# Reordering the slot jobs of a state-space block on four engines, with early x transposes and norm scaling on GpSimd

## The chip, the cores and the metric

The kernel runs on one core of a Trainium2 chip. The metric is the device time of one execution in microseconds (us), lower is better. The engines of the core are TensorE (PE), VectorE (DVE), ScalarE (ACT), GpSimd (POOL) and SyncE (SP, which here only issues DMAs). Each has its own instruction stream, and they meet through semaphores.

## The reference, cut to what matters

The input is 16 sequences of 256 tokens with 256 features. Two sandwich layers follow each other:

```
x = x + layernorm(mamba(layernorm(x)))
x = x + layernorm(experts(layernorm(x)))
```

`mamba` projects each token to x (256), B and C (32 heads with 64 states each, so 2048 columns each), z (256) and a decay per head; convolves x, B and C over 4 taps; applies SiLU; mixes tokens per head, in chunks of 128 tokens, as `Y_diag = (C B^T * L) X` inside a chunk and `Y_off` from the state that the chunk before leaves; multiplies by `silu(z)`, normalises by the root mean square and projects back with `W_out`. `experts` is a choice between two feed-forward nets by a gate. The change touches the first layer alone.

## The kernel before, in words

**Passes and slots.** The mamba block runs `PAIRS = 8` passes of `one_pass(i)`, each for two sequences (512 tokens). A pass has 32 slots. In slot `n` a 128-row tile of B or C is projected; slots 0 and 1 project a tile of x too, so a pass has 34 projections. All engines' streams are written by hand as loops over the same slots. The heads of a pass are mixed `LAG = 11` slots after their tiles, so heads 21 to 31 of a pass, and the jobs named with a trailing "-", run in the first 11 slots of the next pass.

**The ring of a projection.** `project` (L477) makes six matmuls into one of two banks `p_proj`. ACT's `newest_tap` (L755, instruction L775) writes the last tap, and DVE's `taps` (L1149, instruction L1158) adds the other three, named 2, 1, 0. `project` of a tile waits for tap 0 of the tile two before, which used the same bank. On DVE, slot `n` is tap 0 of the tile before, tap 2 of its own, `mix` (L1161, L1164) of one head, tap 1.

**A head.** PE's `decay_exponents` (L534, L547) writes `p_d`, one bank for all heads; ACT's `decays` (L809, L813) takes its exponential; POOL's `causal` (L940, L945) masks it; PE's `scores` (L551, L561) makes C B^T for two heads; DVE's `mix` multiplies the two; PE's `mix_quad` (L566, L577) multiplies four heads with x into `p_y`. `LEAD` (L99) says how many slots ahead of its mix a head's decay is made.

**Small jobs.** All else that PE computes goes through two more banks, `p_t`, taken in turn: the job two places later in the list `JOBS` must wait (`wait_bank`, L300) until the engine named by `taker` (L86) has read the bank. The jobs are ZA (z and decay columns, L492, read by DVE L1108), CST and CSK (cumulative sums, L501 and L508, matmuls L505 and L511; CST needs DVE's `sp` L1121, made from ACT's `softplus` L800 of DVE's `abs_a` L1111), BT (B transposed, L591 and L598, copied to `b_tok` by ACT L816), ST, SX, YO (state of a chunk, its transpose, its output: L613, L622, L637; read by ACT into `st_x`, by DVE into `states` L1146, by DVE into `y_off` L1175), XT (x transposed, copied to `x_pad`), EC (L522), YH, YT, OP (the output's transposes and projection; DVE L1189, L1088 and L1090, L1200) and XH (the next pass's input, split into `xh_hi`, `xh_lo` by `take_norm` L1092). ST of an octet of heads uses `x_dec`, which POOL's `x_decayed` makes from `x_pad`.

**Order in a slot, before.** On PE, `project` is called with a function that is run between its two halves: ST and SX stand there, in the middle of a projection. Then come scores, YO, decay exponents, the quad, BT and the rest (`attend`, L679). ACT runs newest tap, the SiLU of pairs of tiles (`silu_pairs` L778, in slots 1 and 2 of every eight), `softplus` in slot 3, the decays, and then the copies of jobs. Many jobs are taken in the slot in which PE makes them, and the next job that needs the result, or the bank, stands in the same slot or early in the next. DVE's `norm_out` (L1216) and `norm_apply` (L1074) scale four blocks of 128x256 each in a pass.

The queue of SP holds the DMAs of a pass in order: next input, `cs_parts` store, `d_stat` and `d_mov` loads, residual load, x1 store.

The lines on which much turns are these of DVE's and PE's loops:

```python
taps(i, m - 1, 0)
taps(i, m, 2)
if n and now:
    mix(*now)
if n == 4:
    softplus_sum(i)
taps(i, m, 1)
```

Of the kernel before, what the change touches and what calls it, by code (L numbers as in the profile page):

```python
# [12 lines left out]
P = 128  # L13
# [28 lines left out]
def za_blocks(n):  # L42

    return {0: (0, 1), 1: (2,), 2: (3,)}.get(n, ())


def slot_jobs(n, first):
    jobs = []
    g = n - LAG
    q, u = (g % SLOTS) // QH, g % QH  # L50
    tag = "-" if g < 0 else ""
    live = g >= 0 or not first
    if u == 3 and live:
        jobs.append(f"ST{q}{tag}")
    if u == 4 and live:
        jobs.append(f"SX{q}{tag}")
    if u == 5 and live:
        jobs.append(f"YO{q}{tag}")
    jobs += [f"ZA{c}" for c in za_blocks(n)]
    if g in (0, HALF):  # L60
        jobs.append(f"XT{g // HALF}")
    if g == HALF + 1:
        jobs.append("YH0")
    if g == 1 and not first:
        jobs.append("YH1-")
    if u in (0, 1) and live:
        jobs.append(f"BT{q}{u}{tag}")
    if g in (2, HALF + 2):
        jobs.append(f"EC{g // HALF}")
    if n in (4, 5):  # L70
        jobs.append("CST" if n == 4 else "CSK")
    if not first and n in OUT_JOBS:
        jobs.append(OUT_JOBS[n])
    if n == SLOTS - 1:
        jobs += ["XH0+", "XH1+"]
    return jobs


OUT_JOBS = {14: "YT0-", 16: "OP0-", 17: "YT1-", 18: "OP1-"}
JOBS = {first: sum((slot_jobs(n, first) for n in range(SLOTS)), []) for first in (True, False)}  # L80
TAIL_JOBS = ["YO2-", "BT30-", "BT31-", "ST3-", "SX3-", "YO3-", "YH1-", "YT0-", "OP0-", "YT1-", "OP1-", "XE0", "XE1"]
# [4 lines left out]
def taker(name):  # L86

    return "act" if name[:2] in ("BT", "XT", "ST", "EC") or name == "CSK" else "dve"
# [6 lines left out]
assert JOBS_EACH % 2 == 0  # L95
# [3 lines left out]
LEAD = [3, 2, 2, 2, 2, 2, 2, 2]  # L99
# [65 lines left out]
def mamba_block(nc, w_hi, w_lo, u_in, xh_hi, xh_lo, w_up, w_down, u, w_tiles, w_za, z_bias, conv_w, conv_b, d_skip, rms_w, w_out, mats, pick, marks, cs_dram, x1_dram):  # L165


    with ExitStack() as ctx:
# [34 lines left out]
        y_half = sb("y_half", [P, TOK])  # L203
        cs_rest = y_half[0:HEADS, :]
# [123 lines left out]

        def tile_of(n):

            return n % (2 * QT)
# [25 lines left out]
        def _(sp_):  # L357
# [88 lines left out]
            sp_.wait_ge(s_tfull, job("YO2-", PAIRS) + 1)  # L446
# [11 lines left out]
        def _(pe):  # L458
# [18 lines left out]
            def project(i, m, between=lambda: None):  # L477
# [47 lines left out]

            def x_transposes(i, x):
                if x == 0:
                    pe.wait_ge(s_xsilu, i + 1)
# [73 lines left out]
            def chunk_states(i, q, body, tag):  # L602
# [3 lines left out]
                pe.wait_ge(s_xdec, i * 4 + 2 * (q // 2) + 2)  # L606
# [18 lines left out]
            def y_from_state(i, q, body, tag):  # L625

                t = open_job(f"YO{q}{tag}", body)
                if q == 2:
                    wait_taken(pe, "SX2", body - 1)
                else:  # L630
                    wait_taken(pe, f"SX{q}{tag}", body)
# [30 lines left out]
            def some_states(n, i, when, tail=False):  # L662

                now = None if tail and n >= LAG else heads_at(n, i)
                if now:
                    ii, g = now
                    q, u = g // QH, g % QH
                    tag = "-" if n - LAG < 0 else ""
                    if u == 3 and when == "projecting":
                        chunk_states(ii, q, i, tag)  # L670
                    if u == 4 and when == "projecting":
                        state_transposes(ii, q, i, tag)
                    if u == 5 and when == "scored":
                        y_from_state(ii, q, i, tag)

            def ahead_of(n, i, tail=False):
                return [(ii, g) for ii, g in decay_heads(n, i) if not tail or ii != i]

            def attend(n, i, tail=False):  # L679

                ahead = ahead_of(n, i, tail)
                if n == 0 or tail:
                    for ii, g in ahead[:-1]:
                        decay_exponents(ii, g)
                now = None if tail and n >= LAG else heads_at(n, i)
                if now:
                    ii, g = now
                    q, u = g // QH, g % QH
                    tag = "-" if n - LAG < 0 else ""
                    if g % 2 == 0:  # L690
                        scores(ii, g)
                some_states(n, i, "scored", tail)
                for ii, g in ahead[-1:]:
                    decay_exponents(ii, g)
                behind = heads_at(n - 1, i)
                if behind and behind[1] % QUAD == QUAD - 1:
                    mix_quad(behind[0], behind[1] // QUAD)
                if n in (LAG, LAG + HALF) and not tail:
                    x_transposes(i, (n - LAG) // HALF)
                if n == LAG + HALF + 1 and not tail:  # L700
                    y_half_transposes(i, 0, i, "")
                if n == LAG + 1 and i != 0:
                    y_half_transposes(i - 1, 1, i, "-")
                if now:
                    if u in (0, 1):
                        b_transposes(ii, q, u, i, tag)
# [1073 lines left out]
```

## Time and profile before

| what | value |
|---|---|
| median of 3 runs | 1462.65 us (1462.13 to 1467.27) |
| the profiled execution | 1464.08 us, span 1462.3 us |
| busy share PE, DVE, ACT, POOL | 82%, 73%, 53%, 28% |
| mean granted TensorE clock | 0.936 of full speed |
| mamba block, expert block | about 1227 us, about 235 us |

The span is the time from the first to the last instruction; the 1.8 us that the execution takes beyond it lie around it. Busy time of PE is of matmuls, whose ends are modelled. The granted clock has two levels, 1.2 and 2.4 GHz; 1.00 is all at 2.4 GHz, 0.5 all at 1.2 GHz.

### The profile page before, as it was taken

What the parts mean: (1) busy time and instruction counts of PE and PEld (TensorE: products, weight loads), DVE (VectorE), ACT (ScalarE), POOL (GpSimd) and SP (SyncE); (2) the same over time, 40 slices, a digit from 0 to 9 for tenths busy, and PEclk for the clock granted to TensorE, in tenths of its full rate; (3) what the DMA queues carried; (4) which work ended last, traced back from release to release, by engine and by line L of the source; (5) the groups of instructions that cost most, each with busy time, mean ns of one, the idle gap of its engine ahead of it and who ended that gap; (6) DMA issues with size and microseconds to landing.
All of it is one profiled execution on the core that took longest, in us unless ns stands there. A gap on an engine that the chain in (4) does not pass through costs nothing. (4 is left out here: it accounts for less than half of the span.)

```text
span 1462.3 us, 26405 instructions
## 1 busy us (share of the span) xinstructions
PE 1198.5 (82%) x10296; PEld 922.3 (63%) x10296; DVE 1063.6 (73%) x1991; ACT 780.7 (53%) x1150; POOL 408.1 (28%) x489
## 2 busy tenths in 40 slices
PE   3688879878987788788878887888888865999995
PEld 2466656565656565556655655665666544899995
DVE  6768767976887688778876887688668843566754
ACT  2555556555655565556555655565556541445552
POOL 2022112311231123112311231123112320476775
PEclk8989999999999999999999999999899966899998
DMA  6000000100010000000100010001000021021211
GB/s 206 7 2 3 15 8 16 31 1 9 16 30 1 8 16 31 1 8 16 31 0 9 16 31 1 7 16 31 0 8 17 17 87 52 15 87 44 67 50 44
DMA packets 33708, 38.65 MB, mean 26 GB/s; under 512 B 2708, under 2 KB 32180, under 8 KB 33072
## 3 DMA queue, kind: packets, MB, share of 16 engines
q1 hardware_dynamic: 33152, 35.92, 8.0%
q0 software_dynamic: 432, 1.05, 0.4%
q8 instruction: 82, 1.34, 0.4%
q14 instruction: 42, 0.34, 0.1%
HBM read 28.83 MB, written 9.18 MB: 26 GB/s over the span
## 5 line engine op out<-in xcount | busy, mean ns | idle before, releaser
L1158 DVE SCALAR_TENSOR_TENSOR bc<-p_proj,cw,bc 128x510 f32<-128x510 f32 (+2 forms) x768 | 566.0, 741 | 203.8 <-ACT bc L775 197.1
L945 POOL TENSOR_SCALAR_AFFINE_SELECT decay<-decay 128x512 f32<-128x512 f32 x256 | 163.1, 637 | 893.9 <-ACT decay L813 893.9
L775 ACT ACTIVATE bc<-p_proj,cb,cw 128x512 f32<-128x512 f32 x256 | 198.4, 775 | 328.5 <-PE p_proj L462 328.4
L462 PE MATMUL p_proj<-xh_hi,w_hi 128*128 128x512 f32 x544 | 255.3, 469 | 47.1 <-DVE bc L1158 32.5
L462 PE MATMUL p_proj<-xh_lo,w_hi 128*128 128x512 f32 x544 | 223.4, 411 | 0.0
L462 PE MATMUL p_proj<-xh_hi,w_lo 128*128 128x512 f32 x544 | 222.7, 409 | 0.0
L813 ACT ACTIVATE decay<-p_d 128x512 f32<-128x512 f32 x256 | 152.3, 595 | 92.7 <-PE p_d L547 92.1
L1164 DVE TENSOR_TENSOR decay<-p_g,decay 128x512 f32<-128x512 f32 x256 | 174.2, 681 | 17.4 <-PE p_g L561 14.8
L561 PEld LDWEIGHTS p_g<-bc 64*128 64x128 f32 x2048 | 128.6, 191 | 68.0 <-issue 37.4
L561 PE MATMUL p_g<-bc 64*128 64x128 f32 x2048 | 152.4, 289 | 21.9 <-DVE decay L1164 21.0
L462 PEld LDWEIGHTS p_proj<-xh_hi,w_hi 128*128 128x128 f32 x544 | 109.3, 201 | 90.8 <-DVE bc L1158 43.9
L547 PE MATMUL p_d<-d_mov,d_stat 46*128 46x128 bf16 x1024 | 103.4, 223 | 49.0 <-ACT decay L813 46.6
L547 PEld LDWEIGHTS p_d<-d_mov,d_stat 46*128 46x128 bf16 x1024 | 64.4, 96 | 102.8 <-ACT decay L813 60.6
L784 ACT ACTIVATE bc<-bc 128x1024 f32<-128x1024 f32 x128 | 127.8, 1047 | 0.4
L462 PEld LDWEIGHTS p_proj<-xh_hi,w_lo 128*128 128x128 f32 x544 | 108.3, 199 | 26.1
L462 PEld LDWEIGHTS p_proj<-xh_lo,w_hi 128*128 128x128 f32 x544 | 110.0, 202 | 11.4
L1661 DVE TENSOR_TENSOR h_lo<-hid,h_hi 128x512 fp32r<-128x512 f32 x64 | 48.7, 763 | 45.7 <-ACT h_hi L1553 45.6
L577 PE MATMUL p_y<-decay,x_pad 128*32 128x128 f32 x2048 | 78.5, 301 | 3.9 <-DVE decay L1164 3.9
L1462 PE MATMUL p_dn<-w_hi,h_hi 128*128 128x256 f32 x256 | 73.2, 286 | 0.0
L1462 PE MATMUL p_dn<-w_hi,h_lo 128*128 128x256 f32 x256 | 72.6, 284 | 0.0
L1462 PE MATMUL p_dn<-w_lo,h_hi 128*128 128x256 f32 x256 | 72.4, 283 | 0.0
L577 PEld LDWEIGHTS p_y<-decay,x_pad 128*32 128x32 f32 x2048 | 58.5, 119 | 12.2 <-DVE decay L1164 4.1
(156 smaller groups left out, 1954.1 us busy)
## 6 DMA issues: line engine op xcount, KB each, us to landing
x_in<-u SPq DMA_DIRECT2D x9, 512.0 KB, 3.8
bc<-w_tiles SPq DMA_DIRECT2D x4, 1088.0 KB, 11.9
z_raw<-u SPq DMA_DIRECT2D x8, 512.0 KB, 4.0
x_dram<-u_norm SPq DMA_DIRECT2D x8, 512.0 KB, 3.0
x_in<-x_dram SPq DMA_DIRECT2D x8, 512.0 KB, 4.3
x_res<-x_dram SPq DMA_DIRECT2D x8, 512.0 KB, 4.7
out<-y SPq DMA_DIRECT2D x8, 512.0 KB, 3.0
d_mov<-cs_dram SPq DMA_DIRECT2D x64, 12.0 KB
```

Source lines behind the costliest of these rows:

```text
L462: r = nc.tensor.matmul(out, x, y, start=(k == 0 and m == 0), stop=(last and m == 2))
L547: r = nc.tensor.matmul(p_d[:, c * P:(c + 1) * P], d_stat[rows, q, c * P:(c + 1) * P], d_mov[rows, q % 2, k // 2, c * P:(c + 1) * P], start ...
L561: r = nc.tensor.matmul(p_g[e][:, c * P:(c + 1) * P], bc[rows, tb, c * P:(c + 1) * P], bc[rows, tb + 1, c * P:(c + 1) * P], start=True, sto ...
L577: r = nc.tensor.matmul(p_y[32 * k:32 * (k + 1), c * P:(c + 1) * P], x_pad[:, at:at + 32], decay[:, (QUAD * t + k) % NL, c * P:(c + 1) * P] ...
L775: nc.scalar.activation(dst, p_proj[m % 2][:], ACT.Identity, bias=cb[:, m:m + 1], scale=cw[:, m, TAPS - 1:TAPS]).then_inc(s_tap3, 1)
L784: nc.scalar.activation(v, v, ACT.Silu).then_inc(s_silu, 1)
L813: nc.scalar.activation(decay[:, g % NL], p_d[:], ACT.Exp).then_inc(s_exp, 1)
L945: pool.affine_select(out=v, in_=v, compare_op=ALU.is_ge, fill=0.0, base=0, pattern=[[0, NBC], [1, P]], channel_multiplier=-1).then_inc(s_m ...
L1158: nc.vector.scalar_tensor_tensor(out=d3[:, :, shift:], in0=src[:, :, :SEQ - shift], scalar=cw[:, m, w:w + 1], in1=d3[:, :, shift:], op0=AL ...
L1164: nc.vector.tensor_tensor(decay[:, g % NL], p_g[g % 2][:], decay[:, g % NL], ALU.mult).then_inc(s_m, 1)
L1462: r = nc.tensor.matmul(out_, x, y, start=(first and m == 0), stop=(last and m == 2))
L1661: nc.vector.tensor_tensor(h_lo[:, m], hid[:, m % 2], h_hi[:, m].bitcast(F32), ALU.subtract).then_inc(f_hlo, 1)
```

## The change

Every engine's slot loop is written anew. What it does:

- **Jobs.** The order of the list changes, and a job made by PE in slot `n` is read by ACT or DVE at the start of slot `n+1`, ahead of the newest tap (ACT) or of tap 0 of the tile before (DVE). Its user on PE stands a slot later again. For each octet of heads the run is BT, BT, ST, SX, YO in five slots that follow each other, from slot `NEXT = 10`. ZA is spread as 1, 2, 1 over slots 0 to 2 instead of 2, 1, 1. OP stands two slots after its YT.
- **PE.** `project` has no jobs in its middle. In a slot: the quad, the projection, the decay exponents but the last, scores, the last decay exponents, then jobs. The first projection of a pass waits for each half of the split input by itself. XH is made at the start of slot 31.
- **ACT.** In a slot: the last decay of the slot before, job copies, newest tap, other decays, SiLU, softplus.
- **DVE.** Reads of jobs first. `abs_a` moves from slot 2 to slot 3, behind tap 1; `softplus_sum` stays in slot 4 but moves behind tap 1; both cumulative-sum reads stand at the start of slot 5. The last tap 0 of a pass moves into slot 0 of the next; `take_norm` moves ahead of slot 31's tap 2.
- **x early.** A new job XD (four transposes) is copied by ACT to `x_early`, which shares the memory of `y_half`. `x_decayed` uses it once per pass for both halves; XT moves from slots 11 and 27 to 14 and 30.
- **POOL.** `norm_out` and `norm_apply` move from DVE to POOL (eight 128x256 instructions a pass), with the residual add, the powers and the x1 store two to three slots later or as they follow. `x_skipped` is made in two slots.
- `LEAD`'s last entry goes from 2 to 3, so no decays fall between the two SiLU slots of an octet, as before.

```diff
-LEAD = [3, 2, 2, 2, 2, 2, 2, 2]
+LEAD = [3, 2, 2, 2, 2, 2, 2, 3]
...
-            def project(i, m, between=lambda: None):
+            def project(i, m):
...
-                if m == 0:
-                    pe.wait_ge(s_tdone["dve"], taken_before("dve", i))
                 for k in range(KT):
-                    if k:
-                        between()
+                    if m == 0:
+                        pe.wait_ge(s_tdone["dve"], taken_before("dve", i) + k + 1 - KT)
...
+            def early_transposes(i):
+                t = open_job("XD", i)
+                pe.wait_ge(s_xsilu, i + 1)
+                for x in range(XT):
+                    for b in range(2):
+                        r = nc.tensor.transpose(t[:, (2 * x + b) * P:(2 * x + b + 1) * P], xT[:, x, 2 * b * P:(2 * b + 1) * P], ident)
+                r.then_inc(s_tfull, 1)
...
                 for n in range(SLOTS):
-                    if n == 0:
-                        attend(n, i)
+                    quad = quad_at(n, i)
+                    if quad:
+                        mix_quad(*quad)
+                    if n == SLOTS - 1:
+                        norm_transposes(i + 1, i)
                     if n < XT:
                         project(i, 2 * n)
-                    if n:
-                        for ii, g in ahead_of(n, i)[:-1]:
-                            decay_exponents(ii, g)
-                    project(i, seq(n), lambda: some_states(n, i, "projecting"))
-                    for c in za_blocks(n):
-                        project_za(i, c)
-                    if n:
-                        attend(n, i)
+                    project(i, seq(n))
+                    heads_and_octets(n, i)
...
ACT:
+                    for head in last_heads(n, i):
+                        decays(*head)
+                    take_octet(n, i)
+                    if n == NEXT + 1:
+                        take_early_x(i)
...
                     newest_tap(i, seq(n), n)
+                    for head in early_heads(n, i):
+                        decays(*head)
...
                     if n == 3:
                         softplus(i)
-                    for head in decay_heads(n, i) if n else []:
-                        decays(*head)
-                    take_b(n, i)
...
POOL:
+            def norm_out(i, h):
+                pool.wait_ge(s_ln2pow, i + 1)
+                pool.sem_inc(s_held, 1)
+                for c in (2 * h, 2 * h + 1):
+                    pool.tensor_scalar(o_sb[:, c], o_sb[:, c], mv2[:, c, 0:1], rstd2[:, c:c + 1],
+                                       ALU.subtract, ALU.mult).then_inc(s_xn2, 1)
...
DVE:
+                    takes(n, i)
...
                     taps(i, m - 1, 0)
+                    if n == SLOTS - 1:
+                        mix(*now)
+                        take_norm(i)
                     taps(i, m, 2)
-                    if n and now:
+                    if 0 < n < SLOTS - 1 and now:
                         mix(*now)
+                    taps(i, m, 1)
+                    if n == 3:
+                        abs_a(i)
                     if n == 4:
                         softplus_sum(i)
-                    taps(i, m, 1)
-                    if n == 0:
-                        slot_jobs_done(n, i)
-                    for c in za_blocks(n):
-                        take_za(i, c)
-                    if n == 2:
-                        abs_a(i)
```

## Rows read from the trace of the kernel before

**Rows 1.** Line L789, one per pass: duration in ns, first and last start.

```profile
L789 ACT ACTIVATE xT<-xT x8: 1042/1042/1045, 68.0 to 1076.1; 128x1024 f32<-128x1024 f32 x8
```

**Rows 2.** Windows: us, busy PE, PEld, DVE, ACT, POOL, granted clock, DMA, GB/s.

```profile
601.50:746.00 144.50, 120.67 (x1115) 89.31 (x1114) 113.28 (x203) 83.16 (x122) 32.25 (x45) 0.96 0.05 14
```

**Rows 3.** Waits of PE in one pass, 601.2 to 745.7: total us, times, longest.

```profile
PE p_d L547 <- ACT decay L813: 5.3, 6, 1.2
PE p_proj L462 <- DVE bc L1158: 3.5, 4, 1.2
PE p_t L462 <- DVE y_off L1175: 2.9, 1, 2.9
PE p_g L561 <- DVE decay L1164: 2.5, 3, 1.9
PE p_t L598 <- ACT b_tok L816: 2.0, 2, 1.0
PE p_t L462 <- DVE yT_lo L1090: 1.6, 1, 1.6
PE p_t L622 <- ACT st_x L816: 1.4, 3, 0.7
PE p_t L505 <- DVE sp L1121: 1.4, 1, 1.4
PE p_t L511 <- ACT b_tok L816: 1.2, 1, 1.2
PE p_t L637 <- DVE xh_lo L1090: 1.1, 1, 1.1
```

**Rows 4.** Windows of three stretches of that pass, columns as in rows 2.

```profile
594.70:604.00 9.30, 6.39 (x27) 5.06 (x27) 6.52 (x13) 1.71 (x3) 0.73 (x1) 0.82 0.01 2
640.50:652.00 11.50, 7.78 (x72) 6.08 (x72) 6.56 (x10) 8.32 (x11) 1.27 (x2) 0.85 0.00 0
677.00:683.00 6.00, 5.71 (x38) 5.02 (x38) 4.33 (x9) 5.71 (x7) 0.64 (x1) 0.72 0.32 91
```

**Rows 5.** Timeline of ACT, slots 3 and 4: start, us, instruction.

```profile
611.86 0.77 ACT L775 ACTIVATE bc<-p_proj,cb,cw 128x512 f32<-128x512 f32 x1
612.52 0.31 ACT L803 ACTIVATE a_abs<-a_abs 128x128 f32<-128x128 f32 x1
...
616.25 0.78 ACT L775 ACTIVATE bc<-p_proj,cb,cw 128x512 f32<-128x512 f32 x1
617.39 0.61 ACT L816 ACTIVATE b_tok<-p_t 128x512 f32<-128x512 f32 x1
```

**Rows 6.** Timeline of DVE, slots 3 and 4.

```profile
612.66 0.75 DVE L1158 SCALAR_TENSOR_TENSOR bc<-p_proj,cw,bc 128x510 f32<-128x510 f32 x1 [1.06 <-ACT bc L775]
613.33 0.68 DVE L1164 TENSOR_TENSOR decay<-p_g,decay 128x512 f32<-128x512 f32 x1
613.93 1.51 DVE L1158 SCALAR_TENSOR_TENSOR bc<-p_proj,cw,bc 128x508 f32<-128x508 f32 x2
618.33 0.28 DVE L1121 SCALAR_TENSOR_TENSOR sp<-a_log,a_abs 128x128 f32<-128x128 f32 x1
```

**Rows 7.** Lines of POOL and DVE: groups, count, busy us, mean ns, idle before.

```profile
L1580 POOL TENSOR_SCALAR bias<-bd,first_wins 128x256 f32<-128x256 f32 x32 | 31.0, 968 | 2.1 <-DVE second_wins L1657 2.1
L977 POOL TENSOR_SCALAR xd<-xT,dch 128x512 f32<-128x512 f32 x16 | 24.9, 1570 | 0.0
L1219 DVE TENSOR_SCALAR u_norm<-u_norm,mv,rstd 128x256 f32<-128x256 f32 x4 | 1.5, 405 | 0.0
```

**Rows 8.** Timeline of DVE at the end of the mamba block.

```profile
1220.35 1.38 DVE L1219 TENSOR_SCALAR u_norm<-u_norm,mv,rstd 128x256 f32<-128x256 f32 x4 [1.13 <-POOL rstd L950]
```

**Rows 9.** Timeline of PE, transposes of x and the CST job.

```profile
613.35 0.66 PE L598 MATMUL p_t<-mats_sb,bc 128*128 128x128 f32 x4
613.76 0.48 PE L462 MATMUL p_proj<-xh_hi,w_hi 128*128 128x512 f32 x1
618.75 1.03 PE L505 MATMUL p_t<-mats_sb,sp 128*32 128x128 f32 x8 [1.35 <-DVE sp L1121]
```

More of the change, by code:

```diff
@@ L327, in decay_heads, with early_heads, late_heads, last_heads @@
             return found
+        def early_heads(n, i):
+            return [head for head in decay_heads(n, i)[:-1] if head[0] < PAIRS]
+        def late_heads(n, i):
+            return [head for head in decay_heads(n, i)[-1:] if head[0] < PAIRS]
+        def last_heads(n, i):
+            return late_heads(n - 1, i) if n else late_heads(SLOTS - 1, i - 1) if i else []
+        def quad_at(n, i):
+            t = (n - LAG - QUAD - 1) // QUAD
+            if n % QUAD or (i == 0 and t < 0) or (i == PAIRS and t >= 0):
+                return None
+            return (i, t) if t >= 0 else (i - 1, t + NQUAD)
+        def octet(n, i):
+            if not 0 <= n < SLOTS:
+                return None, None, None, None
+            q, v, tag = octet_of(n)
+            if i == 0 and tag or i == PAIRS and not tag:
+                return None, None, None, None
+            return (i - 1 if tag else i), q, v, tag
         def tile_of(n):
@@ L676, in ahead_of @@
[L676 to L683, printed above, removed]
-                        decay_exponents(ii, g)
[L685 to L706, printed above, removed]
-                if n in (LAG + 2, LAG + HALF + 2) and not tail:
-                    off_exponents(i, (n - LAG) // HALF)
@@ L837, in take_off, with take_early_x @@
                 exp_out(e_off[:], t[:, 0:2 * P])
-            def take_states(n, i, tail=False):
-                now = heads_at(n, i)
-                if now and now[1] % QH == 3:
-                    q = now[1] // QH
-                    copy_out(st_x[:], take(f"ST{q}{'-' if n < LAG else ''}", i)[:, 0:2 * P])
+            def take_early_x(i):
+                t = take("XD", i)
+                act.wait_ge(s_parts, i * 3 + 3)
+                copy_out(x_early[:], t[:])
             def take_x(i, x):
@@ L851, in take_x, with take_octet @@
                     act.wait_ge(s_y, i * NQUAD + x * QPH)
[L852 removed]
                 copy_out(x_pad[:].rearrange("p (a w) -> p a w", w=32)[:, :, 0:HDIM],
                          t[:].rearrange("p (a d) -> p a d", d=HDIM))
[L856 to L861 removed]
+            def take_octet(n, i):
+                ii, q, v, tag = octet(n - 1, i)
+                if v in (0, 1):
+                    copy_out(b_tok[:, v], take(f"BT{q}{v}{tag}", i)[:])
+                if v == 2:
+                    copy_out(st_x[:], take(f"ST{q}{tag}", i)[:, 0:2 * P])
             def squares(i):
@@ L1020, in _ @@
             pow_of(rstd2[:], ve2[:], s_ln2pow, s_ln2, PAIRS * 9, PAIRS)
+            for h in range(2):
+                norm_out(PAIRS - 1, h)
             add_residual(PAIRS - 1)
@@ L1351, in _ @@
             out_variance(PAIRS - 1)
-            for h in range(2):
-                norm_out(PAIRS - 1, h)
             take_experts_norm()
```

321 lines of the change are left out of this document (164 added, 157 removed).

## The prediction

> **What bounds the kernel now.** I started from the line that runs once per pass, because the work repeats: it starts at 68.0 us in the first pass and at 1076.1 us in the eighth [rows 1], so a pass takes (1076.1 - 68.0)/7 = 144.0 us. Eight of them are four fifths of the time; the expert block that follows is not touched. The window of one pass [rows 2] shows that no engine is full: PE 120.7 of 144.5 us, DVE 113.3, ACT 83.2, POOL 32.3. The kernel is bound neither by one engine nor by memory (14 GB/s in that row), but by engines that wait for each other. PE has the most work, and its stream is in order, so I read next what PE waits for inside the pass [rows 3]. The sum of the ten rows is 22.9 us, nearly all of the 23.8 us that PE is idle. They fall into two kinds:
>
> - Small jobs. A bank of `p_t` or a copied operand comes too late, and the projection behind it in PE's stream is held up though its own operands are there: 2.9 (second ZA, bank still held by `y_off`), 2.0 and 1.2 (`b_tok`), 1.6 (OP behind the split of YT), 1.4 (`st_x`), 1.4 (CST behind `sp`), 1.1 (YO behind `xh_lo`). Sum 11.6 us.
> - Heads and taps. PE waits for ACT's exponential (5.3), DVE's taps (3.5) or mix (2.5): 11.3 us. Those stand where ACT or DVE is truly late, mostly around the SiLU slots.
>
> Last I looked at the granted clock. Three stretches of the pass are not at full speed [rows 4]: one around the pass boundary with the 2.9 us wait (0.82 over 9.3 us), one at slots 9 to 12 (0.85 over 11.5 us), one behind OP's 1.6 us wait (0.72 over 6.0 us). At a mean clock c a stretch of length T does T x c of full-speed work, so each loses (1 - c) x T: 1.7, 1.7 and 1.7 us.
>
> **The change, part by part, per pass.**
>
> *Waits that should go.* Reading a job one slot later, ahead of everything else on ACT and DVE, and using it a slot later still, gives a copy a whole projection (on PE) to finish behind. On that ground I take these as gone: 2.9 + 1.1 + 1.6 + 1.2 = 6.8 us [rows 3]. They belong to jobs that run only when there is a pass before, so seven passes have them. With them the stretches behind the 2.9 and the 1.6 us waits should stay at full clock: 1.7 + 1.7 = 3.4 us [rows 4]; the lower bound is 0, if other idle time keeps the clock down there. Sum 10.2 us in seven passes, 71.4 us.
>
> *Waits that are paid for elsewhere.* The `b_tok` and `st_x` waits, 2.0 + 1.4 us, should go too. But both `b_tok` copies now stand ahead of a newest tap on ACT instead of behind it. Right behind the two SiLU slots of an octet ACT is the late engine, and a copy takes 0.61 us [rows 5]: one there per octet is 4 x 0.6 = 2.4 us. The copy of XD stands in slot 11, behind such a pair, 0.6 us (a copy of the same size), and its four transposes take PE 613.76 - 613.35 = 0.4 us [rows 9]. 3.4 against 3.4: I count nothing. The bounds are +3.4 us (all copies on the path, waits back) and -3.4 us (all copies under other work).
>
> *The softplus chain, which grows.* This is the cost I find in the diff. `abs_a` moves from the end of slot 2 to the end of slot 3, behind tap 1. Before, ACT began the exponential 612.52 - 611.86 = 0.66 us after the start of slot 3's newest tap [rows 5]. Now it must wait for DVE: tap 2 starts 0.80 us after that newest tap, mix 0.67 later, tap 1 0.60 later, which takes 0.75, and `abs_a` some 0.3 (the length of `sp`) [rows 5, 6]: 3.1 us, so 2.4 us later. What is queued behind the waiting exponential on ACT is the logarithm, the next decay, `b_tok` and slot 4's newest tap, so DVE's slot 4 slips by all of it, and by 0.6 more for the copy. `softplus_sum` moves behind tap 1 of slot 4, 0.75 us. PE's CST waits for it, with all later projections behind it in order. It waits 1.4 us now [rows 3, 9]; I add 2.4 + 0.75 + 0.6 = 3.8 us. The lower bound is 0.75 (if ACT is not what holds PE), the upper one 5.3 (another 1.5 us for the pair of taps that `sp` then waits for). In the two slots PE has little else, so I charge the half-speed time behind it like the other stretches, 1.7 us [rows 4], between 0 and 3.4. Sum 5.5 us in eight passes, 44.0 us.
>
> *DVE to POOL.* DVE loses 8 x 0.405 = 3.2 us of scaling per pass [rows 7]. DVE idles 31 us of a pass, so I count no gain; the bounds are 0 and -3.2. POOL's nearest row is the expert block's scaling of 128x256 by a column, 0.97 us [rows 7]; half of the 128x512 row is 0.79, and two operations in place of one may double it, 1.94. So 6 to 16 us a pass, on an engine that idles 112 us [rows 2]. The masks queued behind each pair wait up to 2 to 4 us, and heads are masked about a slot ahead of their mix: hidden. At the end of the mamba block nothing hides it: DVE's 1.38 us [rows 8] becomes 4 x 0.97 = 3.9 us on POOL, ahead of the residual add and of the store on which the block's end waits: +2.5 us, between 1.8 and 6.4.
>
> By the rows a POOL scaling takes 2.4 times DVE's, 0.97 us against 0.405 [rows 7]. The Trainium skill (GPSIMD Engine Reference, Engine selection) puts elementwise work on VectorE, but calls GpSimd about twice as slow for two-input operations only and near line rate for one input. By that the scaling, which has one tensor input, would take near DVE's time, the end would cost nothing more and the sum would be 1435; no run here shows that rate.
>
> *DMAs.* No DMA is added. The x1 store is issued a few slots later, and `d_mov` of the fourth octet is queued behind it on SP; that load is needed only in the next pass's slot 0. The residual load follows `silu_z`, one slot later, and is used eight slots on. I count nothing. If slots 24 to 31 shrank much, POOL's scaling would wait for the store next.
>
> *Sum.* -71.4 + 44.0 + 2.5 = -24.9 us. The profiled execution took 1464.08 us, 1.8 beyond its span and 1.4 above the median of the runs, so it would be 1439 and the median 1462.65 - 24.9 = 1438.
>
> **The rivals.** (A difference of under 0.5%, about 7 us, is what a measurement of this kernel can't tell from no change.)
>
> *A, larger gain.* If the copies hide fully (-3.4), half of the head and tap waits go too because PE no longer arrives in bursts (-5.6 of 11.3), and slots 9 to 12 stay at full clock (-1.7), a pass is 10.7 us shorter still: 1438 - 8 x 10.7 = 1352 at the extreme, about 1395 at half of that. For it speaks that DVE and PE both have 20% or more to spare in every pass; against it that ACT is full in the SiLU slots whatever the order, and that the copies now stand there.
>
> *B, the wait only moves.* PE's projections run into DVE's taps instead of the banks: the 3.5 us row takes over what the others lose. With only half of the 71.4 us kept, 44.0 + 2.5 - 35.7 gives 1473; without the chain's clock term (8 x 1.7), 1460. Around 1463.
>
> *C, slower: the softplus chain decides.* Its place is slots 3 to 5: DVE's `abs_a`, ACT's exponential and logarithm, DVE's sum, PE's CST, then both cumulative-sum reads ahead of slot 4's tap 0. At its upper bounds, 5.3 + 3.4 us, it costs 69.6 us in eight passes; with the copies on the path half of the time (+1.7, 13.6) and the end 2.5, that is 85.7 against 71.4: 1477. It decides from the point where CST waits 24.9/8 = 3.1 us longer than I forecast, so about 1.4 + 3.8 + 3.1 = 8.3 us in place of 1.4.
>
> *D, it doesn't do what it says.* `p_t` has still two banks; if two jobs in a slot (ZA, YT with BT, XT with YO) still collide, the rows of small jobs come back under other names. Then 1462, within B's reach; it shares B's chance.
>
> **How the numbers follow.** My forecast, 1415 to 1455, has 0.47; A (below 1415) 0.17; B and D (1455 to 1470) 0.13; C (above 1470) 0.23. The range 1395 to 1477 leaves out the lower part of A and the far part of C, under 0.2 together; for the forecast alone, 1415 to 1455. Faster by over 0.5% is the forecast and A, 0.64; the same 0.13; slower 0.23.
>
> **What would show it.** In the profile after, ZA's wait for `y_off`, OP's for `yT_lo`, YO's for `xh_lo` and CSK's for `b_tok` should be gone from PE's waits, and the row of `p_t` L505 (CST) behind `sp` should have grown to some 5 us per pass, with a new wait of ACT for `abs_a` of about 2 us. The clock should be 1.00 at the pass boundary and behind OP, and lower in slots 4 to 6. POOL's scaling should be near 1 us and nobody should wait for it but the end. The pass should be near 141 us. A pass under 136 us or over 144, or a CST wait under 2 us, would show my sum wrong; so would masks that make DVE's mix wait for POOL.

## The result and the profile after

The changed kernel takes 1416.25 us (median of 4 runs, 1414.5 to 1418.8), the kernel before in the same series 1462.39 (1461.6 to 1467.3). The ratio is 0.968, with a 95% interval of 0.965 to 0.971. It is faster by 46 us; the forecast was 25 us, and the result lies 1 us inside the fast end of its range, 1415 to 1455. The profiled execution of after took 1416.54 us and has a span of 1414.8, so the spans differ by 1462.3 - 1414.8 = 47.5 us. The profile says where they lie.

The line of the newest tap runs first at the start of the first pass and last at the end of the eighth, so its first and last start cut the span into passes, end of the block, and expert block. Here is that line in the view of lines (duration in ns, then first and last start), before and after:

```profile
L775 ACT ACTIVATE bc<-p_proj,cb,cw x256: 758/777/781, 30.2 to 1162.5; 128x512 f32<-128x512 f32 x128
```

```profile
L789 ACT ACTIVATE bc<-p_proj,cb,cw x256: 757/778/796, 29.3 to 1126.8; 128x512 f32<-128x512 f32 x128
```

and the first matmul of the expert block in the timeline of PE, before and after:

```profile
1227.79 0.79 PE L1462 MATMUL p_up<-xh_hi,w_hi 128*128 128x512 f32 x1 [9.72 <-DVEq L1716]
```

```profile
1188.54 0.80 PE L1485 MATMUL p_up<-xh_hi,w_hi 128*128 128x512 f32 x1 [13.71 <-DVEq L1739]
```

| part of the span | before | after | change | forecast |
|---|---|---|---|---|
| to the last newest tap (eight passes) | 1162.5 | 1126.8 | -35.7 | -27.4 |
| from there to the expert block | 65.3 | 61.7 | -3.6 | +2.5 |
| expert block (no line of it changed) | 234.5 | 226.3 | -8.2 | 0 |
| sum | 1462.3 | 1414.8 | -47.5 | -24.9 |

The passes in steady state (third to seventh) take 140.0 us, where they took 144.5 on the mean of the same five. Those of before differ among themselves, 142.7 to 147.4; those of after are alike, 140.0 to 140.1. A window of one pass of each, before and after, with columns as in [rows 2]:

```profile
592.90:736.00 143.10, 119.27 (x1112) 88.16 (x1111) 112.30 (x201) 82.65 (x121) 32.25 (x45) 0.96 0.05 14
```

```profile
572.70:712.70 140.00, 120.35 (x1114) 88.43 (x1114) 109.40 (x194) 82.40 (x123) 41.63 (x53) 0.95 0.05 15
```

PE's waits in the pass of after, against [rows 3]:

```profile
PE p_d L581 <- ACT decay L827: 8.2, 9, 3.7
PE p_proj L491 <- DVE bc L1189: 4.1, 5, 1.7
PE p_t L532 <- DVE sp L1152: 1.8, 1, 1.8
PE p_g L595 <- DVE decay L1195: 1.5, 3, 0.5
PE p_t L503 <- DVE y_off L1206: 1.2, 1, 1.2
PE p_proj L491 <- DVE xh_lo L1121: 1.0, 2, 0.7
PE p_t L632 <- ACT bc L798: 0.8, 2, 0.6
```

ZA's wait for `y_off`, OP's for `yT_lo`, YO's for `xh_lo`, and the waits for `b_tok` and `st_x` are gone: 2.9 + 1.6 + 1.1 + 3.2 + 1.4 of [rows 3]. What came instead: 1.2 us for `y_off` and 1.0 for `xh_lo`, now ahead of the next pass's input, and a wait of 3.7 us for a decay that had no like before (the longest was 1.2). PE's idle time, window less busy, went from 23.8 us (143.10 - 119.27) to 19.65, but its busy time did not fall: the clock is 0.95 where it was 0.96. On the mean of the five passes idle time went from 24.0 to 19.6 us and busy time from 120.5 to 120.4, so all of the 4.5 us is waiting that went.

The 3.7 us stand in slots 3 to 5, in the chain that the forecast feared. This is the timeline of after from slot 3's newest tap on, as in [rows 5, 6]: start, us, instruction.

```profile
590.54 0.78 ACT L789 ACTIVATE bc<-p_proj,cb,cw 128x512 f32<-128x512 f32 x1
...
593.27 0.28 DVE L1144 SCALAR_TENSOR_TENSOR a_abs<-a_log 128x128 f32<-128x128 f32 x1
593.59 0.31 ACT L817 ACTIVATE a_abs<-a_abs 128x128 f32<-128x128 f32 x1 [2.27 <-DVE a_abs L1144]
595.21 0.31 ACT L820 ACTIVATE a_abs<-a_abs 128x128 f32<-128x128 f32 x1
596.83 0.60 ACT L827 ACTIVATE decay<-p_d 128x512 f32<-128x512 f32 x1
597.32 0.59 ACT L830 ACTIVATE b_tok<-p_t 128x512 f32<-128x512 f32 x1
597.48 0.60 PE L581 MATMUL p_d<-d_mov,d_stat 46*128 46x128 bf16 x4 [3.68 <-ACT decay L827]
597.80 0.78 ACT L789 ACTIVATE bc<-p_proj,cb,cw 128x512 f32<-128x512 f32 x1
599.88 0.74 DVE L1189 SCALAR_TENSOR_TENSOR bc<-p_proj,cw,bc 128x508 f32<-128x508 f32 x1
600.53 0.28 DVE L1152 SCALAR_TENSOR_TENSOR sp<-a_log,a_abs 128x128 f32<-128x128 f32 x1
600.96 1.89 PE L532 MATMUL p_t<-mats_sb,sp 128*32 128x128 f32 x8 [1.82 <-DVE sp L1152]
602.78 0.80 PE L491 MATMUL p_proj<-xh_hi,w_hi 128*128 128x512 f32 x1
```

ACT waits 2.27 us for `abs_a`; between the exponential and the logarithm, and again behind it, ACT loads a table (1.28 us each in this timeline); the decay behind the logarithm is late; the exponents of the next heads, which share its bank, hold PE for 3.7 us; and `sp`, whose input is ready at 595.52 (the logarithm's end), starts at 600.53, behind slot 4's two taps. The eight matmuls of CST then take 1.89 us where they took 1.03 [rows 9], at the lower clock. Three windows of 6 us over that stretch:

```profile
590.70:596.70 6.00, 3.10 (x42) 2.12 (x41) 2.85 (x5) 3.69 (x5) 0.26 (x1) 0.99 0.00 0
596.70:602.70 6.00, 3.40 (x28) 2.24 (x28) 2.20 (x4) 2.74 (x6) 1.27 (x2) 0.50 0.01 3
602.70:608.70 6.00, 6.00 (x35) 4.70 (x35) 5.08 (x8) 1.60 (x3) 0.31 (x1) 0.65 0.08 18
```

PE is busy for half of the first two windows, the clock falls to 0.50 (1.2 GHz), and the third window, in which PE has work all the time, begins at that clock. By the starts of the newest taps (means of five passes), two intervals at this place grew, from 4.40 to 7.26 and from 6.26 to 8.03 us: 4.6 us lost in a pass. All others together are 9.1 us shorter.

### The profile page after: what moved, and what is told of

Read it like the earlier page. It is cut to its first block and busy times, and to the rows that moved or that the text cites. A ratio compares the mean times of both kernels' runs of the same rounds, so it can differ in the third digit from the quotient of the medians.

```text
span 1414.8 us, 26508 instructions
## 1 busy us (share of the span) xinstructions
PE 1186.7 (84%) x10328; PEld 912.0 (64%) x10328; DVE 1039.0 (73%) x1927; ACT 779.3 (55%) x1158; POOL 483.1 (34%) x553
## 5 line engine op out<-in xcount | busy, mean ns | idle before, releaser
L789 ACT ACTIVATE bc<-p_proj,cb,cw 128x512 f32<-128x512 f32 x256 | 199.0, 777 | 361.1 <-PE p_proj L491 360.5
L491 PE MATMUL p_proj<-xh_hi,w_hi 128*128 128x512 f32 x544 | 248.7, 457 | 55.7 <-DVE bc L1189 34.2
L595 PE MATMUL p_g<-bc 64*128 64x128 f32 x2048 | 155.8, 290 | 16.9 <-DVE decay L1195 16.6
L595 PEld LDWEIGHTS p_g<-bc 64*128 64x128 f32 x2048 | 132.0, 194 | 54.3 <-issue 48.4
L581 PE MATMUL p_d<-d_mov,d_stat 46*128 46x128 bf16 x1024 | 102.3, 221 | 61.7 <-ACT decay L827 61.6
L581 PEld LDWEIGHTS p_d<-d_mov,d_stat 46*128 46x128 bf16 x1024 | 60.8, 95 | 130.9 <-ACT decay L827 77.0
L611 PE MATMUL p_y<-decay,x_pad 128*32 128x128 f32 x2048 | 75.1, 291 | 2.7 <-DVE decay L1195 2.7
L1485 PE MATMUL p_up<-xh_hi,w_hi 128*128 128x512 f32 x128 | 54.0, 422 | 13.7 <-DVEq L1739 13.7
```

The lines of the kernel that those rows point to most:

```text
L491: r = nc.tensor.matmul(out, x, y, start=(k == 0 and m == 0), stop=(last and m == 2))
L581: r = nc.tensor.matmul(p_d[:, c * P:(c + 1) * P], d_stat[rows, q, c * P:(c + 1) * P], d_mov[rows, q % 2, k // 2, c * P:(c + 1) * P], start ...
L595: r = nc.tensor.matmul(p_g[e][:, c * P:(c + 1) * P], bc[rows, tb, c * P:(c + 1) * P], bc[rows, tb + 1, c * P:(c + 1) * P], start=True, sto ...
L611: r = nc.tensor.matmul(p_y[32 * k:32 * (k + 1), c * P:(c + 1) * P], x_pad[:, at:at + 32], decay[:, (QUAD * t + k) % NL, c * P:(c + 1) * P] ...
L789: nc.scalar.activation(dst, p_proj[m % 2][:], ACT.Identity, bias=cb[:, m:m + 1], scale=cw[:, m, TAPS - 1:TAPS]).then_inc(s_tap3, 1)
L1485: r = nc.tensor.matmul(out_, x, y, start=(first and m == 0), stop=(last and m == 2))
```

## The experiments

Times are medians; each series has its own runs of the kernel before, whose medians lie between 1462 and 1468 us, so a difference between kernels of two series is uncertain by some us. For each kernel the change of a steady pass is from the mean of the same five passes.

**Undoing the softplus chain.** The chain was the cost that the forecast saw. Is it what holds PE there, or does it only name the place?

```diff
                     takes(n, i)
+                    if n == 3:
+                        abs_a(i)
+                    if n == 4:
+                        softplus_sum(i)
                     m = seq(n)
...
                     taps(i, m, 1)
-                    if n == 3:
-                        abs_a(i)
-                    if n == 4:
-                        softplus_sum(i)
```

> The changed kernel (1416 us), with one thing moved: DVE's abs_a (slot 3) and softplus_sum (slot 4) stand at the start of their slots, behind the reads of jobs and ahead of tap 0, in place of behind tap 1. Theory (the softplus chain holds PE in slots 3 to 5 by itself): ACT's 2.3 us wait for abs_a, PE's 3.7 us wait for a decay in slot 4 and its 1.8 us wait for sp go, the tiles of slots 5 and 6, which come 7.3 and 8.0 us behind the ones before them, come after 4.4 to 6.3 us again, 4 to 5 us less per pass, and the half-speed stretch behind CST (0.63) goes with them: 8 x 4 to 5 = 32 to 40 us, with the clock up to 45, so 1370 to 1385. Rival (the loss there is the price of work that was moved into these slots, and only changes its place): ACT or DVE holds the same slots with another name, the passes stay near 140.0 us, 1410 to 1418.

Measured: 1368.29 us (1366.6 to 1369.5), 0.933 of before (0.929 to 0.937). A pass takes 133.4 us, 6.65 less than after. The two intervals that had grown lose 7.0 us, the next two gain 0.7, and one at slot 19 loses 0.4. The theory held, with a time just under its range, and the version beats both kernels. Window and largest waits of one pass:

```profile
553.90:687.30 133.40, 116.98 (x1114) 86.21 (x1114) 109.08 (x194) 82.22 (x122) 41.58 (x53) 0.99 0.05 15
```

```profile
PE p_d L581 <- ACT decay L827: 5.8, 9, 1.8
PE p_proj L491 <- DVE bc L1189: 4.7, 6, 1.7
PE p_g L595 <- DVE decay L1195: 1.5, 3, 0.5
```

Of the 6.6 us between this window and after's, idle time is 3.2 (19.65 against 16.42), the other 3.4 is PE's busy time (120.35 against 116.98), for nearly the same matmuls: the clock. So half of what the chain cost was not waiting.

**Which of the two.** Each edit alone:

> The changed kernel, with abs_a alone at the start of its slot; softplus_sum stays behind tap 1 of slot 4. Both moved gave 1368 us, 48 us less. Theory (ACT's wait for abs_a is the larger part, since it also holds the logarithm, a decay, a copy and the newest tap of slot 4): ACT's 2.3 us wait and PE's 3.7 us wait for a decay shrink, 8 x 2.3 us of idle time = 18 us, with the clock behind it up to 40, so 1375 to 1398. Rival (the sum behind tap 1 is what holds CST, whatever ACT does): 0 to 6 us, 1410 to 1416.

> The changed kernel, with softplus_sum alone at the start of slot 4, ahead of tap 0, and abs_a behind tap 1 of slot 3 as in the change. Theory (abs_a holds ACT, and the sum only adds the tap ahead of it): the sum comes some 1 us earlier at most, PE's 1.8 us wait for sp shrinks to 0.3 to 1.0 and the decay's 3.7 us wait stays: 8 x 0.75 = 6 us, up to 14 with clock, 1402 to 1410. Second possibility: the sum, now ahead of tap 0 and waiting for the late logarithm, holds the taps, and nothing is gained or a little is lost, 1416 to 1425. Rival (the sum is what holds): 1370 to 1395.

Measured: 1394.5 us (1391.3 to 1398.6) with `abs_a` early, 1391.8 (1389.5 to 1393.8) with the sum early; -3.46 and -3.72 us a pass, together 7.2, against 6.65 for both at once. The first is as expected. The second is not: I had charged the sum's place at 0.75 us, and it is worth as much as `abs_a`'s; the time lies where the rival put it. With the sum early `sp` follows the logarithm at once, though ACT's wait stays:

```profile
583.61 0.31 ACT L817 ACTIVATE a_abs<-a_abs 128x128 f32<-128x128 f32 x1 [2.27 <-DVE a_abs L1144]
585.23 0.31 ACT L820 ACTIVATE a_abs<-a_abs 128x128 f32<-128x128 f32 x1
585.57 0.29 DVE L1152 SCALAR_TENSOR_TENSOR sp<-a_log,a_abs 128x128 f32<-128x128 f32 x1 [2.00 <-ACT a_abs L820]
```

Behind tap 1 it had to wait for slot 4's newest tap too, which stands behind a decay and a copy on ACT: 5.0 us from the logarithm's end to `sp` in the timeline of after, 0.03 here.

**The chain in the kernel before.** The same move, made alone in the old order:

```diff
                         mix(*now)
+                    taps(i, m, 1)
+                    if n == 3:
+                        abs_a(i)
                     if n == 4:
                         softplus_sum(i)
-                    taps(i, m, 1)
...
-                    if n == 2:
-                        abs_a(i)
```

> The kernel before (1462 us), with abs_a moved from the end of slot 2 to behind tap 1 of slot 3 and softplus_sum behind tap 1 of slot 4, as the change does, and nothing else. Theory (the chain costs by itself what the forecast charged it, 5.5 us a pass, or what undoing it gave in the changed kernel, 6 us): 8 x 5.5 to 6 = 44 to 48 us, 1500 to 1515. Rival (in the old order something else is late in the same slots and covers part of it): 1462 to 1480.

Measured: 1499.4 us (1495.4 to 1501.9), 1.024 of before (1.016 to 1.031), +35 us by the medians. A steady pass takes 5.6 us longer, where the forecast charged 5.5. The medians lie just under the expected 1500. In the profiled execution the passes took 46.7 us more, but the end 2.7 and the expert block 6.3 us less, which the edit doesn't touch; and the executions of the kernel before spread over 1451 to 1471 in these series. Its waits show the same sign as after's, an ACT wait of 2.3 us for `abs_a` and one long wait of PE for a decay, while CST's wait hardly changes:

```profile
PE p_d L547 <- ACT decay L813: 7.7, 6, 3.4
...
PE p_t L505 <- DVE sp L1121: 1.6, 1, 1.6
```

**The bank at the pass boundary.** One line of the change in the kernel before:

```diff
-    return {0: (0, 1), 1: (2,), 2: (3,)}.get(n, ())
+    return {0: (0,), 1: (1, 2), 2: (3,)}.get(n, ())
```

> The kernel before (1462 us), with one thing of the change: the four ZA jobs are spread as 1, 2, 1 over slots 0 to 2 in place of 2, 1, 1. Theory (a held bank at the pass boundary costs the wait and the clock behind it): PE's 2.9 us wait for y_off goes and the granted clock of the boundary rises from 0.82 to 1.00, 2.9 + 1.7 = 4.6 us in seven passes, 32 us, so about 1430. Rival (the wait only moves to the next thing that is late there, a tap, an exponential or the second ZA of slot 1): 0 to 10 us, 1452 to 1462, with the clock of the boundary still below 0.9.

Measured: 1442.4 us (1441.6 to 1443.4), 0.9835 of before (0.979 to 0.988): -24 us by the medians and -21 by the profiled spans, between the two expectations. A steady pass is 3.4 us shorter, not 4.6, on the mean of five that differ: 142.9, 144.1, 138.5, 140.0 and 140.3. These are the windows of the second and third of them:

```profile
446.40:590.50 144.10, 120.77 (x1112) 88.28 (x1111) 112.38 (x201) 82.55 (x122) 32.14 (x45) 0.95 0.05 14
590.50:729.00 138.50, 115.41 (x1112) 84.38 (x1111) 112.15 (x201) 82.41 (x122) 32.13 (x45) 1.00 0.05 15
```

The wait for `y_off` is gone in every pass, but PE's idle time in the faster of the two is 23.1 us, only 0.7 less than before: the rival is right about the waits, of which 1.1 came back behind an x tile's tap, 1.2 behind other taps and 0.3 behind ZA's reading. On the mean of the five passes idle time is 1.1 us less and busy time 2.3, so two thirds of the gain are busy time, the clock's. What recurs is the boundary: the interval behind the first newest tap is 6.5 us in every pass, where it was 8.8 on the mean, and the clock is 1.00 there. In the faster pass the clock is 1.00 throughout, the three low stretches of [rows 4] gone though two of them were not touched; in the slower one stretches away from the boundary are low, and the pass takes what it took before. The kernel before varies in the same way (0.93 to 0.98 in its five passes), so that part of the gain is not shown to be the edit's.

**Copies ahead of the tap or behind it.** ACT's copies of jobs in the changed kernel, moved behind the newest tap:

```diff
-                    take_octet(n, i)
-                    if n == NEXT + 1:
-                        take_early_x(i)
...
                     newest_tap(i, seq(n), n)
+                    take_octet(n, i)
+                    if n == NEXT + 1:
+                        take_early_x(i)
```

> The changed kernel, with ACT's copies of jobs (two b_tok and one st_x an octet, one x_early a pass) behind the newest tap of their slot in place of ahead of it. Theory (a copy ahead of a newest tap delays the taps behind it, and its user on PE comes a slot later anyway): 0.6 us less in the slots where ACT is late, up to 4 x 0.6 + 0.6 = 3 us a pass, 1392 to 1410. Rival (the place ahead of the tap is what keeps banks of p_t free in time): the waits for b_tok and st_x come back, 2.0 + 1.4 us a pass and some clock behind them, 1435 to 1450. Third reading, that both places are covered: 1416 within 5 us.

Measured: 1447.5 us (1445.0 to 1448.6), 31 us slower than after, 3.35 us a pass. Of the 32 us between the profiled spans 6.8 lie in the expert block, of which more below. The rival holds. The waits come back:

```profile
PE p_t L648 <- ACT b_tok L830: 4.1, 4, 1.2
...
PE p_t L632 <- ACT b_tok L830: 1.5, 2, 0.8
```

So "read in the next slot" is worth nothing for these waits if it means a place behind that slot's newest tap: `b_tok` costs 5.6 us here, 3.2 in [rows 3]. The place ahead of the tap is what pays. A copy there does delay its tap (the intervals of slots 2 to 5 are 0.5 us shorter each with the copies behind), but that costs less than the banks.

**The scaling on POOL.** `norm_out` and `norm_apply` back on DVE, in the same slots and at the end, all else as after:

> The changed kernel, with norm_out and norm_apply (eight 128x256 scalings a pass, four at the end of the block) back on DVE in the same slots, all else as after. Theory (DVE is not what bounds slots 24 to 29, so the move to POOL is worth nothing inside a pass and costs at the end): passes the same within 0.3 us, the end of the block 4.83 - 1.4 = 3.4 us shorter, so about 1413. Rival (relief of DVE is where the gain of the late slots comes from): 8 x 0.405 = 3.2 us of DVE work lands on the path, 1 to 3 us a pass, 1416 - 3 + 7 to 21 = 1420 to 1434.

Measured: 1435.5 us (1428.9 to 1437.9), 19 us slower than after and just above the rival's range; the profiled one, the fastest of the four, has a span of 1427.1. The rival holds inside a pass: 142.1 us, 2.1 longer on the mean. Slots 25 to 31 lose 3.1 us (the newest tap of slot 26 comes 5.8 us behind that of slot 25 instead of 4.0); two of the five passes, at a clock of 0.96 where the other three have 0.94, win most of it back in slots 4, 5 and 19. The theory holds at the end: from the last newest tap to the expert block 57.75 us against 61.7. These are POOL's groups in after, with mean ns, against [rows 7]:

```profile
L1006 POOL TENSOR_SCALAR u_norm<-u_norm,mv,rstd 128x256 f32<-128x256 f32 x32 | 38.9, 1226 | 0.2 <-POOL rstd L962 0.2
L1015 POOL TENSOR_SCALAR u_norm<-x_in,mv,rstd 128x256 f32<-128x256 f32 x32 | 38.9, 1225 | 0.0
```

The timeline of POOL at the end of the block, after, against [rows 8]:

```profile
1177.28 4.83 POOL L1006 TENSOR_SCALAR u_norm<-u_norm,mv,rstd 128x256 f32<-128x256 f32 x4 [0.21 <-POOL rstd L962]
1182.19 2.34 POOL L967 TENSOR_TENSOR u_norm<-u_norm,z_raw 128x1024 f32<-128x1024 f32 x1
```

And DVE's group in the experiment:

```profile
L1230 DVE TENSOR_SCALAR u_norm<-u_norm,mv,rstd 128x256 f32<-128x256 f32 x32 | 11.6, 410 | 1.1 <-POOL rstd L962 1.1
```

Three times DVE's duration, and still right for the passes, since POOL has the room there; wrong for the four at the end, where the residual add waits for all 4.83 us.

**OP one slot after YT.** In the changed kernel the list has `15: YT0, 16: OP0, 18: YT1, 19: OP1` in place of 15, 17, 18, 20, and DVE reads OP in slots 17 and 20.

> The changed kernel (1416 us), with the output projections OP one slot behind their YT in place of two, and read by DVE one slot earlier. Theory (the second slot is what removed PE's 1.6 us wait for yT_lo, and the clock of 0.72 behind it): 1.6 to 3.3 us in seven passes come back, 11 to 23 us, 1427 to 1440. Rival (the split now stands at the start of DVE's slot and OP behind a projection on PE, so one slot covers it): 1412 to 1420, with no wait for yT_lo in the passes.

Measured: 1422.3 us (1420.9 to 1422.8), some 6 us slower than after and 1.1 us a pass. No wait for `yT_lo` comes back, so one slot covers the split and the rival is right on the mechanism, though the time is 2 us above its range; what is lost shows as 1.9 us instead of 0.8 of BT waiting for the SiLU (L632). It is half a per cent, between kernels of two series, and I draw no more from it.

**The start of the expert block.** 8.2 us of the gain lie in code that did not change. In the kernel before, PE waits there 2.3 us for the gate's weights, whose load is issued only behind the block's first matmul; in after the wait is 0.7 us. Windows of before: from the block's first matmul, and behind the wait.

```profile
1227.80:1235.80 8.00, 5.70 (x19) 4.53 (x19) 1.54 (x4) 3.81 (x5) 0.10 (x1) 0.71 0.64 172
1235.80:1251.80 16.00, 16.00 (x49) 13.34 (x49) 3.65 (x8) 5.27 (x8) 0.00 (x0) 0.52 0.01 2
```

and of after:

```profile
1188.50:1196.50 8.00, 7.27 (x23) 5.44 (x24) 1.62 (x4) 3.81 (x5) 0.00 (x0) 0.66 0.60 176
1196.50:1212.50 16.00, 16.00 (x108) 14.65 (x107) 8.23 (x22) 8.26 (x13) 6.18 (x7) 1.00 0.06 18
```

To test it, the kernel before with the gate's matmuls two tiles later:

```diff
-                    if is_first(i) and m == 1:
+                    if is_first(i) and m == 3:
...
-                    if 1 <= m <= NBC:
-                        gate_logits(i, m - 1)
+                    if 3 <= m <= NBC + 2:
+                        gate_logits(i, m - 3)
```

> The kernel before, with the gate logits of the expert block two tiles later in each of its passes, so that TensorE does not wait 2.3 us for the gate weights near the start of the block. The expert block took 234.5 us before and 226.3 us after, with no line of it changed. Theory (those 8 us are the clock, at 0.52 for 16 us behind that wait): the wait goes, the 16 us run at full clock, the block takes 224 to 227 us and the kernel 1452 to 1456. Rival (the clock is low there for another reason, as the long idle time ahead of the block): the block saves the wait alone, 1460 to 1463.

Measured: 1455.1 us (1451.8 to 1460.5), 0.995 of before (0.992 to 0.998), and in the profiled execution the block takes 1457.2 - 1233.2 = 224.0 us, 10.5 less. The theory holds:

```profile
1241.20:1257.20 16.00, 16.00 (x115) 14.97 (x114) 8.79 (x23) 7.55 (x12) 7.95 (x9) 1.00 0.11 35
```

The wait was 2.3 us, the clock behind it 8. The Trainium skill (TensorE: Matmul & The Clock Gate, HAM oscillation) describes a wait for a DMA between stretches of matmuls after which the next stretch starts at the low clock. The rows of before agree in kind: 2.3 us of wait, then 0.52. How long the low clock lasted, 16 us with PE busy throughout, only the trace tells. A wait alone does not settle it: with 1.2 us of wait at the same place, the kernel with the scaling on DVE had 1.00 in the 16 us that follow, the one with the copies behind the tap 0.57; and with 1.9 us the old order with the chain late had 0.93.

Nor is it shown that the reordering removes the wait. The kernel with `abs_a` alone early has the same code at the end and in the expert block as the changed kernel, but in its profiled execution the wait is back and the block takes 234.4 us:

```profile
PE p_gt L1485 <- DVE gt_lo L1646: 2.0, 1, 2.0
1170.50:1186.50 16.00, 16.00 (x49) 13.25 (x49) 3.95 (x8) 5.28 (x8) 0.00 (x0) 0.52 0.00 0
```

The gate's first matmul starts 6.2 to 6.6 us behind the block's first in all three, before, after and this one; what differs is when PE gets there. In before and here it does so after 4.3 us, since the low clock at which PE leaves the state-space block rose to 1.00 when the block was 2.8 us old; in after it takes 5.5, since the clock rose only after 5.4 us. So the 8.2 us go with the point at which that low clock ends, and no run here shows that the reordering sets it.

**A version that beats both.** The early chain, and two edits of the end: the last four scalings back on DVE, and each half of the subtraction for the expert weights behind a split of YT.

```diff
-            experts_lo("up", 1)
-            experts_lo("dn", 2)
             for h in range(2):
                 take_yT(h, PAIRS)
+                experts_lo(("up", "dn")[h], h + 1)
                 take_out(h, PAIRS)
```

> The changed kernel with abs_a and softplus_sum at the start of their slots (1368 us), and two edits of the end of the state-space block: the last norm_out's four scalings back on DVE, and each of DVE's two w_lo subtractions of the expert weights (2.24 us) behind a split of YT in place of ahead of both. Theory (both stand on the path at the end of the block): 4.83 - 1.4 = 3.4 to 4.0 us for the scaling, and 3.5 to 4.5 us for the subtractions, which then lie beside PE's output projections: 1360 to 1361. Rival (the weights' loads, the gate's or the first x of the expert block arrive no earlier, so that block starts to wait): less than half, 1364 to 1368.

Measured: 1360.2 us (1358.5 to 1362.4), 0.928 of before (0.924 to 0.932). 8.1 us less than with the early chain alone, the time that the theory gave. But the end itself, from the last newest tap to the expert block, is 54.8 us against 60.5, 5.7 less, where the theory added up 6.9 to 8.5; the rest lies in passes that the edits don't touch. Which of the two edits gave how much was not measured.

> The kernel with the two edits of the end, and the gate logits of the expert block two tiles later too. Theory (if the earlier start makes the wait for the gate weights grow towards the 2.3 us of the kernel before, the clock falls behind it for some 16 us, and the later logits prevent it): the expert block takes 224 to 226.5 us here whatever it takes without this edit, 1358 to 1361. Rival (nothing is lost there): the same as without the edit, within 2 us.

Measured: 1359.0 us (1356.7 to 1359.9), 0.927 of before (0.922 to 0.932). The expert block takes 224.5 us against 226.3, but the wait for the gate's weights had stayed at 0.7 us without the edit, so the theory's condition did not arise. The two kernels can't be told apart by the times.

## Why the prediction was right, and where its sum was off

**The steady passes: right, by sums that partly cancel.** The forecast for a pass with one before it was 5.5 - 10.2 = -4.7 us, the steady passes gave -4.5. That it is so close is luck: the five passes of before spread over 4.7 us, and the parts are not those of the forecast. The forecast took 1.7 us of the 4.7 from the clock (3.4 won, 1.7 lost) and 3.0 from waits; measured, 0.1 us is busy time and 4.4 is waits. Its terms, where an experiment measured them:

| term, per pass | forecast | measured |
|---|---|---|
| softplus chain | +5.5 | +6.65 (undone in after), +5.6 (done in before) |
| ZA's bank, wait and clock | -2.9 - 1.7 | -3.4 (done in before) |
| other small waits and the clock behind OP | -5.6 | not measured singly |
| scaling off DVE | 0 (bounds 0 and -3.2) | -2.1 (undone in after; 3.1 in slots 25 to 31) |
| copies ahead of the tap | 0 | 3.35 worse when behind it |

What the measured terms leave for the other waits is -4.5 - 6.65 + 3.4 + 2.1 = -5.6, the forecast's own number; that is a remainder, from terms taken singly in different kernels, and not a measurement. No run undoes the early transposes of x, PE's new order in a slot or `LEAD` by itself, so what they give stays open. The chain's price was right and its inner working half right: ACT's wait for `abs_a` was forecast at about 2 and is 2.3 us, but in the steady passes CST's wait did not grow to 5 us. It is 1.8; the delay shows a step earlier, as the 3.7 us wait for a decay. By the forecast's own sign (a CST wait under 2 us) that counts against its sum, yet both the size and the cause stood the test. The size per part was wrong: 0.75 us for the sum's place, which by itself gives 3.7.

**The step that failed is the count of passes, and what lies outside them.** Three places and 1.3 us in the six passes between make up the 22.6 us that the gain is larger:

- The first pass was charged with the chain alone, +5.5, since "they belong to jobs that run only when there is a pass before". Up to the second pass's first tap it gained 4.6 us instead (159.8 against 155.2 us), 10.1 more than charged. The chain does cost there, 4.6 us by slot 5, and here CST's wait is the one that was forecast: 4.7 us, where it was 1.9. But other waits fell, PE's for decays from 6.8 to 2.9 us and for taps from 7.7 to 5.7, and need no pass before.

```profile
PE p_t L532 <- DVE sp L1152: 4.7, 1, 4.7
```

- The last pass and the end gained 5.2 us together (1.6 and 3.6), where the forecast had 4.7 - 2.5 = 2.2: 3.0 more. They belong together, since the new order puts the transposes of XH ahead of the last newest tap: the interval before that tap is 3.3 us longer, and behind it PE is busy for 30.58 us in place of 35.22. POOL's scaling, 1.2 us each and not 0.97, cost the end 4.0 us against the version with DVE's, and 2.4 to 2.7 in the other kernels that have it (60.1 to 60.5 us against 57.75); the bound was 6.4. I had not costed the other waits there at all.
- The expert block's 8.2 us: a term of the clock in unchanged code, which I did not look for, and which the kernel with `abs_a` alone early does not show.

A term inside the passes was mis-sized too. DVE's 3.2 us I called idle cover, as DVE idles 31 us of a pass. In the pass from 592.9 only 5.9 of them lie in slots 25 to 31, and none in slot 25, where the work put back cost most; 3.1 of the 3.2 us were on the path in those slots.

**The clock.** Right at the boundary (1.00) and in slots 4 to 6 (0.50 to 0.65). Not right behind OP: two windows of 6 us in slots 18 to 21 (656.7 to 668.7) still have 0.90 and 0.82. The mean clock of the execution went only from 0.936 to 0.940, that of the eight passes stayed at 0.950. In sum the clock gave the passes nothing in after and held back what the kernel with the early chain then shows: 0.964 over the execution. Of the other signs, POOL's scaling is at 1.2 us and not 1, and masks hold nobody: nearly all of the 34 us that DVE idles ahead of `mix` in the whole execution end with PE's scores.

**The rivals.** C's mechanism, the softplus chain, was real and is the largest single cost that an experiment found in the changed kernel, 48 us; it did not reach the point from which it decides, and the waits removed outweigh it. B is what happened at ZA's bank for the idle time alone: 1.1 us of the 2.9 stayed won on the mean. A's larger gain is where the kernel lands once the chain is undone. And the page's rule of near line rate for one tensor input (the Trainium skill, GPSIMD Engine Reference, Engine selection) does not hold here: 1.226 us on POOL against 0.410 on DVE.

## What to carry to other kernels

When jobs are moved to other slots, follow the longest chain that crosses engines (here DVE, ACT, DVE, PE) from its first input to its last reader in the new order, and put its links at the start of a slot, ahead of work that itself waits: two links of 0.28 us behind taps cost some 48 us of 1416. Price a wait of TensorE twice, once as idle time and once as the clock behind it, look for the second in code that you don't touch, and read it over several passes, since it comes and goes. Count idle cover slot by slot, not over a pass, and cost the first pass, the last one and the drained end by themselves.

## What the hardware showed that I had not expected

- The low clock outlasts its cause. In the expert block of before PE was busy for 16.00 of 16.00 us at 0.52, behind a wait of 2.3 us; behind 0.7 us the same code ran at 1.00, and behind 2.0 us, in the kernel with `abs_a` alone early, at 0.52 again.
- Removing one wait of 2.9 us took 1.1 us of idle time and 2.3 of busy time off the mean steady pass: more of what such an edit gives can be busy time. In one pass the clock was then 1.00 throughout, in two others it was 0.95.
- A scaling of 128x256 with two operations takes POOL 1.226 us, one with a single multiplication 0.968 [rows 7], DVE 0.410 with two.
